# Normalization on ScalarE with gate sums in two PSUM banks, and a slot table built eight pairs at a time

## The diff under test

Normalization: VectorE makes the reciprocal and then shift = -mean * reciprocal; ScalarE makes x_tok as Identity(x_res * rstd + shift), four instructions for a block. On ScalarE channels(b - 1) comes ahead of deviation(b). The gates alternate between banks 6 and 7, and TensorE waits for the last output of attention (which is read from bank 7) ahead of the first gate. Slot table: VectorE compares eight columns in one instruction; ScalarE multiplies seven of the eight col operands by the token number, VectorE does the eighth in one instruction; the ring holds two pieces of eight columns in place of four pieces of four.

```diff
-    HOT = 4
-    RING = 4 * HOT
+    HOT = 8
+    RING = 2 * HOT
...
-        ps_g = psum[:, 6, 0:TS * E].rearrange("p (s e) -> p s e", s=TS)
+        ps_g = psum[:, 6:8, 0:TS * E].rearrange("p u (s e) -> p u s e", s=TS)
...
             def gate(b):
                 pe.wait_ge(chan_copied, b + 1)
-                if b > 0:
-                    pe.wait_ge(logits_ready, b)
+                if b > 1:
+                    pe.wait_ge(logits_ready, b - 1)
...
             pe.wait_ge(o_copied, HEADS * SB)
+            pe.wait_ge(out_ready, HEADS * SB)
             gate(0)
...
+            def normalize(b):
+                act.wait_ge(shift_ready, b + 1)
+                if b >= 2:
+                    act.wait_ge(tok_stored[b % 2], DMA * (b // 2))
+                    act.wait_ge(chan_ready, b - 1)
+                for s in range(TS):
+                    last = nc.scalar.activation(x_tok[:, b % 2, s], x_res[:, b % 2, s], ACT.Identity,
+                                                bias=shift[:, s], scale=rstd[:, s])
+                last.then_inc(tok_ready, 1)
+
             deviation(0)
+            normalize(0)
             for b in range(1, HEADS):
+                channels(b - 1)
                 deviation(b)
-                channels(b - 1)
+                normalize(b)
                 if 3 <= b < 7:
                     split(b - 3)
...
+            for piece in range(NP2 // HOT):
+                act.wait_ge(col_ready, piece + 1)
+                if piece >= 2:
+                    act.wait_ge(hot_used, piece - 1)
+                for i in range(piece * HOT + 1, (piece + 1) * HOT):
+                    last = nc.scalar.activation(col_tok[:, i % RING], col_hot[:, i % RING], ACT.Copy,
+                                                scale=tok_f[:, i // NT, i % NT:i % NT + 1])
+                last.then_inc(col_tok_ready, 1)
...
-            def normalize(b):
-                u = b % 2
+            def scales(b):
                 dve.wait_ge(std_ready, b + 1)
+                if b > 0:
+                    dve.wait_ge(tok_ready, b)
                 nc.vector.reciprocal(rstd[:], std[:]).then_inc(rstd_ready, 1)
                 dve.wait_ge(rstd_ready, b + 1)
-                if b >= 2:
-                    dve.wait_ge(tok_stored[u], DMA * (b // 2))
-                    dve.wait_ge(chan_ready, b - 1)
-                for s in range(TS):
-                    last = nc.vector.tensor_scalar(x_tok[:, u, s], x_res[:, u, s], moments[:, s, 0:1], rstd[:, s],
-                                                   ALU.subtract, ALU.mult)
-                last.then_inc(tok_ready, 1)
+                nc.vector.scalar_tensor_tensor(shift[:], moments[:, :, 0:1], -1.0, rstd[:], ALU.mult, ALU.mult
+                                               ).then_inc(shift_ready, 1)
...
-            for i in range(NP2):
-                if i % HOT == 0 and i >= RING:
-                    dve.wait_ge(hot_used, (i - RING) // HOT + 1)
-                nc.vector.tensor_scalar(row_hot[:, i % RING], iota_f[:], row_f[:, i:i + 1], None, ALU.is_equal)
-                last = nc.vector.tensor_scalar(col_tok[:, i % RING], iota_f[:, 0:N_COLS], col_f[:, i:i + 1],
-                                               tok_f[:, i // NT, i % NT:i % NT + 1], ALU.is_equal, ALU.mult)
-                if i % HOT == HOT - 1:
-                    last.then_inc(hot_ready, 1)
+            for piece in range(NP2 // HOT):
+                i = piece * HOT
+                at = slice(i % RING, i % RING + HOT)
+                rest = slice(i % RING + 1, i % RING + HOT)
+                if piece >= 2:
+                    dve.wait_ge(hot_used, piece - 1)
+                    dve.wait_ge(col_tok_ready, piece - 1)
+                nc.vector.tensor_tensor(col_hot[:, rest], iota(HOT - 1, N_COLS), wide(col_f[:, i + 1:i + HOT], N_COLS),
+                                        ALU.is_equal).then_inc(col_ready, 1)
+                nc.vector.tensor_tensor(row_hot[:, at], iota(HOT, P), wide(row_f[:, i:i + HOT], P), ALU.is_equal)
+                nc.vector.tensor_scalar(col_tok[:, i % RING], iota_f[:, 0:N_COLS], col_f[:, i:i + 1],
+                                        tok_f[:, i // NT, i % NT:i % NT + 1], ALU.is_equal, ALU.mult
+                                        ).then_inc(hot_ready, 1)
```

More of the change, by code:

```diff
@@ L815, in back_phase @@
         row_hot = sb("row_hot", [P, RING, P], F32R)
+        col_hot = sb("col_hot", [P, RING, N_COLS], F32)
         col_tok = sb("col_tok", [P, RING, N_COLS], F32R)
+        shift = sb("shift3", [P, TS, 1], F32)
         tab = sb("tab", [P, N_COLS], F32)
@@ L864, in back_phase @@
         weight_stored = sem("weight_stored")
+        col_ready = sem("col_ready")
+        col_tok_ready = sem("col_tok_ready")
         hot_ready = sem("hot_ready")
+        shift_ready = sem("shift3_ready")
         hot_used = sem("hot_used")
@@ L960, in gate @@
                 pe.wait_ge(chan_copied, b + 1)
-                if b > 0:
-                    pe.wait_ge(logits_ready, b)
+                if b > 1:
+                    pe.wait_ge(logits_ready, b - 1)
                 for s in range(TS):
                     for c in range(CC):
-                        mm = nc.tensor.matmul(ps_g[:, s], x_chan[:, b % 2, c, s * P:(s + 1) * P], w_gate[:, c],
+                        mm = nc.tensor.matmul(ps_g[:, b % 2, s], x_chan[:, b % 2, c, s * P:(s + 1) * P], w_gate[:, c],
                                               start=c == 0, stop=c == CC - 1)
@@ L995, in _ @@
                     pe.wait_ge(hot_ready, i // HOT + 1)
+                    pe.wait_ge(col_tok_ready, i // HOT + 1)
                 mm = nc.tensor.matmul(ps_tab[:], row_hot[:, i % RING], col_tok[:, i % RING], start=i == 0,
@@ L1050, in residual @@
                     dve.wait_ge(res_stored[u], DMA * (b // 2))
+                    dve.wait_ge(tok_ready, b - 1)
                 nc.vector.tensor_tensor(x_res[:, u], ps_x[:, u], x_blk[:, b % 4], ALU.add).then_inc(res_ready, 1)
                 dve.wait_ge(res_ready, b + 1)
-                if b > 0:
-                    dve.wait_ge(tok_ready, b)
                 for s in range(TS):
@@ L1063, in residual @@
                 last.then_inc(moments_ready, 1)
-            def normalize(b):
-                u = b % 2
+            def scales(b):
                 dve.wait_ge(std_ready, b + 1)
+                if b > 0:
+                    dve.wait_ge(tok_ready, b)
                 nc.vector.reciprocal(rstd[:], std[:]).then_inc(rstd_ready, 1)
                 dve.wait_ge(rstd_ready, b + 1)
-                if b >= 2:
-                    dve.wait_ge(tok_stored[u], DMA * (b // 2))
-                    dve.wait_ge(chan_ready, b - 1)
-                for s in range(TS):
-                    last = nc.vector.tensor_scalar(x_tok[:, u, s], x_res[:, u, s], moments[:, s, 0:1], rstd[:, s],
-                                                   ALU.subtract, ALU.mult)
-                last.then_inc(tok_ready, 1)
+                nc.vector.scalar_tensor_tensor(shift[:], moments[:, :, 0:1], -1.0, rstd[:], ALU.mult, ALU.mult
+                                               ).then_inc(shift_ready, 1)
             def add_bias(b):
                 dve.wait_ge(gate_ready, b + 1)
-                nc.vector.tensor_tensor(logits[:, b * TS:(b + 1) * TS], ps_g[:],
+                nc.vector.tensor_tensor(logits[:, b * TS:(b + 1) * TS], ps_g[:, b % 2],
                                         b_gate[:].rearrange("p (s e) -> p s e", s=1).to_broadcast([P, TS, E]),
@@ L1140, in _ @@
             residual(0)
-            normalize(0)
+            scales(0)
             residual(1)
-            normalize(1)
+            scales(1)
             last_invert()
             residual(2)
-            normalize(2)
+            scales(2)
             last_norm()
@@ L1150, in _ @@
                 residual(b)
-                normalize(b)
+                scales(b)
                 add_bias(b - 2)
@@ L1195, in _, with wide, iota @@
             then(nc.vector.tensor_copy(row_f[:], row_i[:]))
-            for i in range(NP2):
-                if i % HOT == 0 and i >= RING:
-                    dve.wait_ge(hot_used, (i - RING) // HOT + 1)
-                nc.vector.tensor_scalar(row_hot[:, i % RING], iota_f[:], row_f[:, i:i + 1], None, ALU.is_equal)
-                last = nc.vector.tensor_scalar(col_tok[:, i % RING], iota_f[:, 0:N_COLS], col_f[:, i:i + 1],
-                                               tok_f[:, i // NT, i % NT:i % NT + 1], ALU.is_equal, ALU.mult)
-                if i % HOT == HOT - 1:
-                    last.then_inc(hot_ready, 1)
+            def wide(v, n):
+                return v.rearrange("p (i n) -> p i n", n=1).to_broadcast([P, v.shape[-1], n])
+            def iota(i, n):
+                return iota_f[:, 0:n].rearrange("p (i n) -> p i n", i=1).to_broadcast([P, i, n])
+            for piece in range(NP2 // HOT):
[11 more added lines that the diff above has]
```

(1 more changed line is left out.)

## What the kernel has to compute

```python
# x [1, 256, 64, 64]: 4096 tokens of 256 channels
x = x + _L0_conv_ref(_ln_c(x), w_qkv, w_proj, temperature)   # 8-head attention over 4096 tokens, then w_proj
t = _to_tokens(x)
t = t + _L0_ffn_ref(_ln_t(t), Wg, bg, W1, b1, W2, b2)        # 8 experts, the top 2 of each token
...
def _ln_t(v, eps=1e-5):
    m = jnp.mean(v, axis=-1, keepdims=True)
    s = jnp.var(v, axis=-1, keepdims=True)
    return (v - m) / jnp.sqrt(s + eps)
...
gate_logits = xf @ Wg + bg
top_w, top_i = jax.lax.top_k(gate_logits, TOP_K)
```

## Baseline

| | before |
|---|---|
| median of 3 runs | 1825.18 us (1824.41 to 1825.73) |
| profiled execution | 1824.68 us, span 1822.9 us |
| last scores and products of attention end | about 1251.3 us |
| projection, gates and routing | about 1251 to 1325.7 us |
| slot table loop | 1325.7 to 1354.3 us |
| first gather of the expert stage | 1357.37 us |
| granted TensorE clock, whole span | 0.975 |

### Profiler output for the unedited kernel

One profiled execution on the slowest core, in us unless ns is written; L12 is line 12 of the kernel. 1 busy time (PEld: TensorE's weight loads), 2 busy tenths in 40 slices (PEclk: granted clock), 3 DMA queues, 4 the chain that ended last, 5 costly groups with the idle time before them and its releaser, 6 DMA issues. The chain is left out here.

```text
span 1822.9 us, 30487 instructions
## 1 busy us (share of the span) xinstructions
PE 1745.0 (96%) x11420; PEld 1076.1 (59%) x11421; DVE 1477.4 (81%) x1419; ACT 1331.7 (73%) x1756; POOL 237.7 (13%) x242
## 2 busy tenths in 40 slices
PE   8979999999999999999999999999749999999997
PEld 6864444444444444444444444445749999999997
DVE  6867999999999999999999999998775555455543
ACT  4548888889889888888888888884206665655543
POOL 3000000000000000000000000000004544455544
PEclk9989999999999999999999999999859999999998
DMA  3663003003002002002002002004314433344223
GB/s 111 210 223 75 3 1 67 4 1 68 3 1 65 6 1 65 6 1 62 10 1 62 9 1 82 1 1 151 126 27 114 93 64 76 79 92 92 44 44 41
DMA packets 59742, 99.56 MB, mean 55 GB/s; under 512 B 11061, under 2 KB 41525, under 8 KB 58165
## 3 DMA queue, kind: packets, MB, share of 16 engines
q1 hardware_dynamic: 45244, 78.21, 14.7%
q0 software_dynamic: 14400, 20.01, 6.7%
HBM read 59.75 MB, written 35.29 MB: 52 GB/s over the span
## 5 line engine op out<-in xcount | busy, mean ns | idle before, releaser
L663 ACT ACTIVATE probs<-psum 128x1024 f32<-128x1024 f32 x1024 | 967.8, 1036 | 129.7 <-PE psum L571 122.4
L698 DVE TENSOR_TENSOR group_sum<-group_sum,probs 128x2048 f32<-128x2048 f32 x416 | 953.5, 2292 | 41.9 <-ACT probs L663 1.9
L571 PE MATMUL psum<-q_rows,k_rows 128*128 128x512 f32 x2048 | 594.8, 418 | 11.0 <-POOL ident L919 10.9
L571 PEld LDWEIGHTS psum<-q_rows,k_rows 128*128 128x128 f32 x2048 | 350.7, 188 | 372.4 <-ACT probs L663 303.2
L583 PE MATMUL psum<-probs,v_tokens 128*32 128x512 f32 x4096 | 513.1, 601 | 0.0
L1439 ACT ACTIVATE h_raw<-ps_h,b_cur 128x256 f32<-128x256 f32 x296 | 122.3, 464 | 158.8 <-PE ps_h L1390 156.5
L583 PEld LDWEIGHTS psum<-probs,v_tokens 128*32 128x32 f32 x4096 | 98.8, 109 | 222.9 <-issue 169.3
L1489 DVE TENSOR_TENSOR h_parts<-h_raw,h_parts 128x512 fp32r<-128x512 f32 x148 | 102.4, 693 | 133.9 <-ACT h_parts L1444 133.9
L1344 POOL DMA_INDIRECT out<-y,s_cols x74 | 120.2, 1625 | 62.1 <-DVE y L1504 39.6
L922 POOL MEMSET dump_zero<- 128x512 f32 x1 | 0.5, 533 | 970.3 <-PE psum L571 970.3
L1390 PE MATMUL ps_h<-xt_parts,w_first 128*128 128x256 f32 x960 | 120.6, 285 | 1.9 <-DVE xt_parts L1476 1.5
(11 more groups left out here) (170 smaller groups left out, 1043.2 us busy)
## 6 DMA issues: line engine op xcount, KB each, us to landing
qk_parts<-parts SPq DMA_DIRECT2D x32, 512.0 KB, 3.4
w_raw<-W SPq DMA_DIRECT2D x16, 1024.0 KB, 5.7
k_rows<-qk_parts SPq DMA_DIRECT2D x21, 512.0 KB
q_rows<-qk_parts SPq DMA_DIRECT2D x7, 1024.0 KB
x_blk<-x SPq DMA_DIRECT2D x8, 512.0 KB, 3.7
x_blk<-x_rows SPq DMA_DIRECT2D x8, 512.0 KB, 5.2
out<-x_res SPq DMA_DIRECT2D x8, 512.0 KB, 3.3
tok<-x_tok SPq DMA_DIRECT2D x8, 512.0 KB, 3.6
```

The source lines that it names most:

```text
L571: mm = nc.tensor.matmul(ps_s[:, unit % NS, j * TB:(j + 1) * TB], k_rows[:, h % 2, kt * P:(kt + 1) * P], q_rows[:, h % 2, q0:q0 + TB], star ...
L663: nc.scalar.activation(probs[:, m % NP, half * HQ:(half + 1) * HQ], ps_s[:, unit % NS], ACT.Exp).then_inc(exp_done, 1)
L698: nc.vector.tensor_tensor(group_sum[:, (NG * n + g) % 2], first, probs[:, m % NP], ALU.add).then_inc(add_done, 1)
```

## Forecast, written ahead of the run

All work between attention's end and the experts' first gather was taken to be on the path, with VectorE bounding the slot table. 1825.2 - 9 (slot table) + 5 (projection) = 1821.2 us; predicted 1821 us, range 1816.5 to 1825.5.

## Measured

The edit hardly moved the run time (+0.23%).

The changed kernel took 1830.13 us (median of 12 runs, 1827.31 to 1831.22) against 1825.43 us of the kernel before (12 runs). The ratio is 1.0023, with a 95% interval of 1.0014 to 1.0032. It is 4.7 us slower by the medians, where 4 us faster was forecast, and outside the range.

The account below looks back on a forecast made before the run.

Parts of the forecast that it names:

- The forecast's 5 us: Projection stage: routing sums 3.5 us later, or 5 us if TensorE's clock falls in the new pause.
- the same three terms: Projection loss: later start of block 3 (4.5 us), longer period of four blocks (4.8), part hidden behind the last block (-4.3).
- The slot table: Slot-table loop, bounded by VectorE: about 19.5 us instead of 28.60, a gain of 9 us.
- VectorE's terms: Slot table, eight pairs: VectorE instructions of about 1.15, 0.7 and 0.25 us, about 2.1 us in place of 3.4.
- The term of ScalarE: Slot table: ScalarE's seven short multiplications take 1.4 us, estimated from 464 ns for 256 elements.
- The start of block 3: Projection: first gate waits for attention's last output, so the third projection starts about 3 us later; 1.5 more if clock falls.
- The period of blocks 3 to 6: Projection: VectorE's split waits for ScalarE's behind four normalizations; period rises from 6.4 to about 7.6 us for four blocks.
- What the second bank and the earlier copy gave back: End of projection: second logits' choice hides part and block 6's gate comes forward; 4.3 us taken as hidden.
- The way to end slower that I named: Projection: clock falls at the new pause, stays half through several projections, adding some 15 us, half hidden: 1829 us; slower 0.09.

## Looking back

### Why the prediction was wrong

**The main cause.** The changed kernel was slower because its projection stage lost 11.8 us up to the start of the slot table (8.1 + 6.5 - 2.7), more than the 7.5 us that the table won. The loss has two parts, and each was undone by moving one thing. TensorE waits for attention's last output ahead of the first gate, and its clock falls in that pause: with the wait moved to the second gate alone the kernel took 1822.8 us. ScalarE does its half of the weight split (the rounded high part of an expert weight, from which VectorE makes the rest) behind the normalizations, and VectorE waits for it: with the split ahead of them alone it took 1820.8 us. With both moves it took 1813.5 us, against 1830.1 us of the changed kernel and about 1825 us before. The forecast's 5 us were made of the same three terms (4.5 + 4.8 - 4.3); every one of them was too favourable, the first by most.

**The slot table: right in kind, too large by 1.5 us.** The prediction had VectorE build the operands of eight pairs in three instructions while ScalarE multiplies. I put the loop at 19.5 us, 9 us less; it took 21.07, 7.5 less, and with the new table alone the kernel took 1817.3 us. VectorE's terms held (1.22, 0.76 and 0.32 us). The term of ScalarE was mis-sized: seven multiplications took 1.88 us, not 1.4. Since two pieces fill the ring, that length comes back as VectorE's wait of 0.6 us in every second piece; this is read from the timeline, no run had a longer ring. These are the groups of ScalarE in the changed kernel, from 1250 to 1365 us (count, busy us, mean ns of one, idle time before):

```profile
L1041 ACT ACTIVATE x_tok<-x_res,shift,rstd 128x256 f32<-128x256 f32 x32 | 16.6, 589 | 3.5 <-DVE shift L1097 3.5
```

```profile
L1061 ACT ACTIVATE col_tok<-col_hot,tok_f 128x82 fp32r<-128x82 f32 x56 | 15.1, 350 | 10.1 <-DVE col_hot L1232 10.0
```

I had scaled from an activation of 256 elements at 464 ns, which has a per-row bias but a fixed scale. The normalization has both per row, and took 589 ns for the same 256 elements. The Trainium skill (ScalarE: Activation LUTs, What ACT_TABLE_LOAD costs) puts an ACTIVATE with fixed operands at 186 ns + 0.833 ns an element, and about 93 ns more for each operand given by row. By that rule the normalization takes an estimated 585 ns and the short multiplication 347 ns; the trace has 589 and 350. For the activation of 464 ns, which reads PSUM and has one such operand, the same rule gives an estimated 492 ns, and there the trace is lower.

**The start of block 3: the step that failed.** The prediction saw that the first gate would wait for attention's last output, put the projection of block 3 (its "third projection") 3 us later, and added 1.5 us in case TensorE's clock fell. The projection started 6.8 us later and the residual behind it 8.1 us later. Three things make up these 8.1 us.

The wait itself was mis-sized, 4.1 us and not 3. In the kernel before, attention's last output was done at 1272.2 us, and this is the gate that now waits for it:

```profile
1268.21 1.85 PE L965 MATMUL psum<-w_gate,x_chan 128*128 128x8 f32 x16
```

The prediction compared 1272.2 with the start of the projection, 1269.91, and left out the 1.7 us from the gate's start to the projection's. Second, attention's last output itself came 0.9 us later: VectorE makes it behind the residual of block 2, which had been held up ahead of that (the last paragraph of this step). Third, the clock cost 3.1 us and not 1.5: behind the new pause of 3.3 us TensorE's clock was at half for about 6 us, and gate and projection took 8.6 us in place of 5.5. With matrix products put into TensorE's pauses, whose sums nobody reads, and every wait kept, the clock stayed at 1.00, the same two took 5.5 us and the kernel 1827.4; with the wait moved the gate started 3.4 us sooner and the clock stayed up there as well.

With the wait moved, 1.6 us against the kernel before are left. By the traces they come with the normalizations on ScalarE, which are on the path here and take 2.08 us a block in place of the 1.6 I had for them and the 1.38 of VectorE before. TensorE stands still for 2.0 us ahead of the turn of block 0, in place of 1.1, and this turn starts 0.8 us later. The other 0.8 us come behind it: the clock fell after this pause too, and the projection of block 2 took 5.25 us in place of 3.62. No run changed the normalizations themselves.

**The period of blocks 3 to 6: right in kind, short by a quarter.** I expected 7.6 us a block in place of 6.4 because VectorE's split waits for ScalarE's; it was 8.05 us (9.4 for the block that also makes the constants), by the longer normalizations. Over the four blocks the loss was 6.45 us where I had 4.8. VectorE's saving, 1.2 us of instructions a block, was worth nothing while it waited 3.0 us: with the split ahead of the normalizations the same four blocks took 24.9 us in place of 33.6.

**What the second bank and the earlier copy gave back: right in kind.** I took 4.3 us to be hidden behind the last block. The gate of block 6, which TensorE began 5.3 us after the residual of block 7 before, now followed that of block 5 at once. The choice of experts started 4.2 us after the residual of block 7 in place of 9.1, but the last gate (3.58 us at half clock) then ended last, and 2.75 us remained. Which of the two gave how much was not taken apart.

**The sum.** The forecast had -9 and +5, and the trace has -7.5 and +11.8. The way to end slower that I named, a clock that falls at the new pause and stays at half through the projections of blocks 3 to 6, came to 1829 us. That this is near the measured 1830 is luck: the clock did fall, but was back at full before block 4, and where it fell once more, for block 7's projection (6.01 us), the four blocks took the same 33.55 us as in the kernel with the wait moved, which ran that projection in 3.70 us (and block 6's in 5.78). The 6.5 us of those blocks came from the order of the split.

### What to carry to other kernels

When work moves from a full engine to an idle one, look at what else the idle engine does in program order: a short copy put behind the moved work held up the engine that was to be relieved, here for 3 us a block, and put ahead of it the same four blocks took 8.6 us less. A wait that protects a shared PSUM bank belongs directly ahead of the first instruction that writes this bank; one gate too early it cost 3.4 us, and 3.1 more because TensorE's clock fell with the pause. Cost a moved activation by one with the same kinds of operands, not only the same size. When an instruction is made to wait, compare the end of the wait with the start of that instruction, not with the start of the one behind it.

### What the runs showed of the hardware

TensorE's clock fell around a pause of only 2.1 us. In the changed kernel it was idle from 1261.96 to 1264.05 us; the granted clock was 0.50 to 0.54 from there to 1267.5 and 1.00 after, and the turn of block 0 took 1.97 us where that of block 1 took 1.04. These are the stretches directly behind the pause:

```profile
1264.00:1267.00 3.00, 2.95 (x11) 2.77 (x12) 0.85 (x6) 0.94 (x2) 0.00 (x0) 0.51 0.74 255
1267.00:1271.60 4.60, 4.58 (x26) 3.81 (x25) 1.73 (x4) 2.34 (x6) 0.00 (x0) 0.95 0.79 248
```

Behind the pause of 3.3 us it was at half from about 1274.3 to 1281.1 us, over the whole gate and half of the projection. The length of the pause did not decide alone. With the wait moved, the clock fell about 1.3 us after TensorE had taken up work again behind a pause of 1.7 us:

```profile
1290.62 1.09 PE L960 MATMUL psum<-ident,x_tok 128*128 128x128 f32 x8 [1.70 <-ACT x_tok L1042]
...
1291.55 3.10 PE L970 MATMUL psum<-w_gate,x_chan 128*128 128x8 f32 x16
```

In the changed kernel the same pause of 1.70 us ahead of the same turn left the clock at 1.00, and the gate behind it took 1.85 us. In the kernel before, the pause ahead of the turn of block 0 was 1.1 us and the granted clock of the whole stretch up to block 3 was 1.00. What tells these cases apart is not shown. The Trainium skill (TensorE: Matmul & The Clock Gate, What's actually happening) says that the clock has two levels, half and full, and depends on how busy the engine was shortly before. The trace agrees on the two levels, with gates of 3.56 us at one and 1.85 us at the other.

For each float32 product of 128x256 that the program issues the trace has two records, which took about 0.44 us together at full clock: the twelve that filled the second pause are 24 records and took 5.34 us.
